# A fused Mamba, mixture-of-experts, attention and low-rank kernel: the next sequence's turned rows copied ahead of the last chunk's root, their norm dealt out over four chunks, and the first tap of the convolution on ScalarE

## The chip, the cores and the metric

The kernel runs on one core of a Trainium2 chip. The metric is device time in microseconds (us) for one execution, taken as the median of several runs. A profiled execution of the same kernel gives the trace; its own time stands beside its span in the table below.

## What is computed

The program has two layers over four sequences of 512 tokens with 512 features, all in fp32: a Mamba block, a mixture of experts, attention, and a routed low-rank layer. Each sublayer is added to the rows `xs`. The change lies in the Mamba block alone. For one sequence it is, cut to what matters:

```
x   = layernorm(u)                       # over 512 features, no weights
z, xBC, dt = split(x @ W_in.T)           # 1024, 1536, 16 columns
conv = conv_b
for k in range(4):                       # four taps, causal, per channel
    conv = conv + pad(xBC)[:, k:k + l, :] * conv_w[:, k]
xBC = silu(conv)
x, B, C = split(xBC)
dt  = softplus(dt + dt_bias)
y   = chunked_scan(x, dt, A, B, C, D)    # state carried from chunk to chunk
y   = y * silu(z)
y   = group_rms_norm(y) * norm_weight    # 8 groups of 128
u   = u + y @ W_out.T
```

## The kernel before, in words

`program` runs the stages one behind the other, each in a block of its own with its own semaphores; `mamba` is the first. There each of the five engines has a stream of instructions written out by hand in the order in which it must issue them; only semaphores tie the streams together. An instruction that waits holds everything behind it on its engine. Every engine runs `sequence(b)` for the four sequences (the first and the last unrolled, the two between in a loop), and within a sequence the work goes in this order.

**Rows in.** VectorE's `norm` (L318 to L333) makes the layernorm of four tiles of 128 tokens: four `bn_stats` (L323), four `bn_aggr` (L326), the variance plus epsilon (L328), a wait for ScalarE's `root` (L245), a reciprocal (L330) and four subtract-and-multiply instructions into `xn` (L332). TensorE turns each tile (L469, two PSUM banks in turn), ScalarE copies it to `xnT` (L261). The turn of tiles 2 and 3 waits for the copies of tiles 0 and 1.

**dt.** TensorE's L480 multiplies `xnT` into 16 columns per tile; VectorE makes the softplus from it (L345 to L361), with an exponential on ScalarE (L267). GpSimd then builds `V`, 128x2048, for the first chunk (L213).

**Convolution.** For each of 12 channel tiles, TensorE's L493 makes 512 tokens in PSUM (four banks in turn), ScalarE copies them to `raw` (L273, two buffers), VectorE makes the first tap as one multiply-and-add with bias (L368) and the other three by L371, and ScalarE applies Silu (L276, one tile late). Then TensorE turns the first four channel tiles back (L505), which waits for ScalarE's copies to `xB` (L285).

**Four chunks of 128 tokens.** In each, TensorE makes the gate z (L525), the segment sums (L534), small sums (L539), the products of B and C (L543); ScalarE makes Silu of z (L291) and the exponentials `E` (L300); GpSimd makes `xdt`, `xD` (L225) and the next chunk's `V` (L213), but no `V` behind the third chunk; VectorE masks the products into `Gm` (L385), multiplies `E` (L389), and so on to the group norm of y (L419 to L428), in whose middle ScalarE takes a square root (`group_root`, L247). The turn of the normed y (`turn_out`, L450) and the output projection (`project_out`, L457) of a chunk run one chunk late on TensorE; those of the last chunk run in the next sequence, behind its convolution.

**What crosses the boundary between sequences.** VectorE calls `norm(b + 1)` at the head of chunk 2 (`NORM_AT`, L380), so the next sequence's rows are ready early. TensorE turns them right behind the last chunk's L563. ScalarE, however, ends `sequence(b)` with `group_root(b, TPS - 1)` (L310) and only then comes to the copies L261 of the next sequence. That root waits for the group sums of the last chunk.

VectorE's dependent instructions go through `chain.done`, which lets the next one wait until the last has finished.

Of the kernel before, what the change touches and what calls it, by code (L numbers as in the profile page):

```python
# [17 lines left out]
ALU = mybir.AluOpType  # L18
ACT = mybir.ActivationFunctionType
# [3 lines left out]
SEQS, SEQ, D = 4, 512, 512  # L23
TPS = SEQ // P
TILES = SEQS * TPS
KD = D // P
LN_EPS = 1e-5
# [3 lines left out]
MT = CONV // P  # L31
# [53 lines left out]
def mamba(nc, io, xs, cst, tbl, zi):  # L85
# [3 lines left out]
    with ExitStack() as ctx:  # L89
        W_TILES = 4  # L90

        def sb(name, shape, dt=F32):
            return ctx.enter_context(nc.sbuf_tensor("a_" + name, shape, dt))
# [3 lines left out]
        def sem(name):  # L97
            sems.append(ctx.enter_context(nc.semaphore("a_" + name)))
            return sems[-1]
# [3 lines left out]
        cw = sb("cw", [P, MT, TAPS])  # L103
        cb = sb("cb", [P, MT])
        nw = sb("nw", [P, KI])
        hv = sb("hv", [P, 3, HEADS])
        st6 = sb("st6", [P, TPS, 6])
        mv = sb("mv", [P, TPS, 2])
        sd = sb("sd", [P, 3, TPS])
        xn = sb("xn", [P, TPS, D])  # L110
        xnT = sb("xnT", [P, KD, SEQ])
        raw = sb("raw", [P, 2, SEQ + TAPS - 1])
        acc = sb("acc", [P, 2, SEQ])
# [20 lines left out]
        cst_ld, tbl_ld, small_ld = sem("cst_ld"), sem("tbl_ld"), sem("small_ld")  # L134
        x0_ld, x_ld, dt_ld, z_ld = sem("x0_ld"), sem("x_ld"), sem("dt_ld"), sem("z_ld")
        xbc_ld = [sem(f"xbc_ld{i}") for i in range(MT // W_TILES)]
        prep = sem("prep")
        neg_a = sem("neg_a")
        w_out_ready = sem("w_out_ready")
        step = sem("step")  # L140
# [1 line left out]
        ln_var, ln_sd, xn_ready = sem("ln_var"), sem("ln_sd"), sem("xn_ready")  # L142
        xT_ps, xT_ready = sem("xT_ps"), sem("xT_ready")
        dt_ps, dt_abs, dt_exp, dA_ready = sem("dt_ps"), sem("dt_abs"), sem("dt_exp"), sem("dA_ready")
        xbc_ps, raw_ready, conv_done, xc_ready = sem("xbc_ps"), sem("raw_ready"), sem("conv_done"), sem("xc_ready")
# [13 lines left out]
        NORM_AT = 2  # L159
# [11 lines left out]
        def sequences(eng, one):  # L171

            one(0)
            with eng.Fori(1, SEQS - 1) as b:
                one(b)
            one(SEQS - 1)

        def is_at(b, place):
            return isinstance(b, int) and b == place
# [61 lines left out]
        @block.scalar  # L241
        def _(eng):
            def root(b):
                eng.wait_ge(ln_var, b + 1)
                eng.activation(sd[:, 1, :], sd[:, 0, :], ACT.Sqrt).then_inc(ln_sd, 1)  # L245

            def group_root(b, c):  # L247
                eng.wait_ge(gn_var, b * TPS + c + 1)
                eng.activation(gn[:, 2, :], gn[:, 1, :], ACT.Sqrt).then_inc(gn_sd, 1)

            def turned(b, c):

                for j in range(2):
                    eng.wait_ge(yT_ps, b * (2 * TPS) + 2 * c + j + 1)
                    eng.activation(yT[:, 4 * j:4 * j + 4, :], ps[:, 4 + j, :].rearrange("p (k n) -> p k n", k=4),
                                   ACT.Copy).then_inc(yT_ready, 1)

            def sequence(b):
                for t in range(TPS):
                    eng.wait_ge(xT_ps, b * TPS + t + 1)  # L260
                    eng.activation(xnT[:, :, chunk(t)], ps[:, 6 + t % 2, :].rearrange("p (k n) -> p k n", k=KD),  # L261
                                   ACT.Copy).then_inc(xT_ready, 1)
                if is_at(b, 0):
                    eng.wait_ge(small_ld, 7 * 16)
                    eng.activation(hv[:, 1, :], hv[:, 1, :], ACT.Exp).then_inc(neg_a, 1)
                eng.wait_ge(dt_abs, b + 1)
                eng.activation(sp[:, 2, :], sp[:, 1, :], ACT.Exp, scale=-1.0).then_inc(dt_exp, 1)  # L267
                for m in range(MT + 1):
                    if m < MT:
                        eng.wait_ge(xbc_ps, b * MT + m + 1)  # L270

                        eng.wait_ge(conv_done, b * MT + max(m - 1, 0))
                        eng.activation(raw[:, m % 2, TAPS - 1:], ps[:, 2 + m % 4, :], ACT.Copy).then_inc(raw_ready, 1)  # L273
                    if m >= 1:
                        eng.wait_ge(conv_done, b * MT + m)
                        eng.activation(xc[:, m - 1, :], acc[:, (m - 1) % 2, :], ACT.Silu).then_inc(xc_ready, 1)  # L276
                if is_at(b, 0):
                    for k in range(KI):
                        eng.activation(w_out[:, k, :], w_out[:, k, :], ACT.Copy, scale=nw[:, k:k + 1])\
                           .then_inc(w_out_ready, 1)  # L280
                else:
                    turned(b - 1, TPS - 1)
                for c in range(TPS):
                    eng.wait_ge(xb_ps, b * TPS + c + 1)
                    eng.activation(xB[:, c, :], ps[:, 6 + c % 2, :], ACT.Copy).then_inc(xb_ready, 1)  # L285
                for c in range(TPS):

                    eng.wait_ge(y_ready, b * TPS + max(c - 1, 0))
                    for j in range(2):
                        eng.wait_ge(z_ps, b * (2 * TPS) + 2 * c + j + 1)  # L290
                        eng.activation(zs[:, c % 2, 512 * j:512 * j + 512], ps[:, j, :], ACT.Silu).then_inc(z_ready, 1)  # L291
                    if c >= 1:
                        group_root(b, c - 1)
                    if c == NORM_AT and not is_at(b, SEQS - 1):
                        root(b + 1)

                    eng.wait_ge(yd_ps, b * TPS + c)
                    for j in range(4):
                        eng.wait_ge(seg_ps, b * (4 * TPS) + 4 * c + j + 1)
                        eng.activation(E[:, 4 * j:4 * j + 4, :], ps[:, 2 + j, :].rearrange("p (h l) -> p h l", h=4),  # L300
                                       ACT.Exp).then_inc(e_ready, 1)
                    eng.wait_ge(sums_ps, b * TPS + c + 1)

                    eng.wait_ge(yo_used, b * TPS + c)
                    eng.wait_ge(s_ready, b * TPS + c)
                    eng.activation(ex[:, :, :], ps[:, 1, 0:3 * HEADS].rearrange("p (a h) -> p a h", a=3),
                                   ACT.Exp).then_inc(ex_ready, 1)
                    if c >= 1:
                        turned(b, c - 1)
                group_root(b, TPS - 1)  # L310

            root(0)
            sequences(eng, sequence)
            turned(SEQS - 1, TPS - 1)

        @block.vector
        def _(eng):
            def norm(b, chain):  # L318
                eng.wait_ge(x0_ld, 16)
                if not is_at(b, 0):  # L320
                    eng.wait_ge(x_ld, 16)
                for t in range(TPS):
                    ins = eng.bn_stats(st6[:, t, :], xs[:, b * TPS + t, :])  # L323
                chain.done(ins)
                for t in range(TPS):
                    ins = eng.bn_aggr(mv[:, t, :], st6[:, t, :])  # L326
                chain.done(ins)
                eng.tensor_scalar(sd[:, 0, :], mv[:, :, 1], LN_EPS, None, ALU.add).then_inc(ln_var, 1)  # L328
                eng.wait_ge(ln_sd, b + 1)
                chain.done(eng.reciprocal(sd[:, 2, :], sd[:, 1, :]))  # L330
                for t in range(TPS):
                    eng.tensor_scalar(xn[:, t, :], xs[:, b * TPS + t, :], mv[:, t, 0:1], sd[:, 2, t:t + 1],  # L332
                                      ALU.subtract, ALU.mult).then_inc(xn_ready, 1)  # L333

            def add_out(b, c):
                eng.wait_ge(o_ps, b * TPS + c + 1)
# [2 lines left out]
            def sequence(b):  # L339
                chain = Steps(eng, step)  # L340
# [21 lines left out]
                                  ALU.mult).then_inc(dA_ready, 1)  # L362

                for m in range(MT):
                    eng.wait_ge(raw_ready, b * MT + m + 1)

                    eng.wait_ge(xc_ready, b * MT + max(m - 1, 0))
                    chain.done(eng.tensor_scalar(acc[:, m % 2, :], raw[:, m % 2, 0:SEQ], cw[:, m, 0:1], cb[:, m:m + 1],  # L368
                                                 ALU.mult, ALU.add))
                    for k in range(1, TAPS):  # L370
                        ins = eng.scalar_tensor_tensor(acc[:, m % 2, :], raw[:, m % 2, k:k + SEQ], cw[:, m, k:k + 1],  # L371
                                                       acc[:, m % 2, :], ALU.mult, ALU.add)
                        if k < TAPS - 1:
                            chain.done(ins)
                    ins.then_inc(conv_done, 1)
# [1 line left out]
                if not is_at(b, 0):  # L377
                    add_out(b - 1, TPS - 1)
                for c in range(TPS):
                    if c == NORM_AT and not is_at(b, SEQS - 1):  # L380
                        norm(b + 1, chain)

                    for j in range(2):
                        eng.wait_ge(g_ps, b * (2 * TPS) + 2 * c + j + 1)
# [48 lines left out]
            eng.memset(S[:, :, :], 0.0).then_inc(prep, 1)  # L433
            eng.memset(zi[:, :], 0)
            chain = Steps(eng, step)
            norm(0, chain)
            chain.clear()
            eng.wait_ge(neg_a, 1)
            eng.tensor_scalar(hv[:, 1, :], hv[:, 1, :], -1.0, None, ALU.mult).then_inc(prep, 1)
# [1841 lines left out]
```

## Time and profile before

| | |
|---|---|
| median of 3 runs | 3145.69 us (3142.33 to 3149.5) |
| the profiled execution's own time | 3143.35 us |
| its span, first to last instruction | 3141.6 us |
| mean granted TensorE clock | 0.944 of full speed |
| Mamba stage | from 0 to about 790 us of the span |

How to read it: the profile is of one execution on one core. PE is TensorE's matmuls, PEld its weight loads, DVE VectorE, ACT ScalarE, POOL GpSimd. An fp32 matmul is issued as two, so a product of 512 columns appears as two of them. A matmul's duration holds its pipeline, so the sum of durations is more than the busy time. The granted clock is in parts of 2.4 GHz: 0.5 is 1.2 GHz.

### The profile page before, as it was taken

What the parts mean: (1) busy time and instruction counts of PE and PEld (TensorE: products, weight loads), DVE (VectorE), ACT (ScalarE), POOL (GpSimd) and SP (SyncE); (2) the same over time, 40 slices, a digit from 0 to 9 for tenths busy, and PEclk for the clock granted to TensorE, in tenths of its full rate; (3) what the DMA queues carried; (4) which work ended last, traced back from release to release, by engine and by line L of the source; (5) the groups of instructions that cost most, each with busy time, mean ns of one, the idle gap of its engine ahead of it and who ended that gap; (6) DMA issues with size and microseconds to landing.
All of it is one profiled execution on the core that took longest, in us unless ns stands there. A gap on an engine that the chain in (4) does not pass through costs nothing. (4 is left out here: it accounts for less than half of the span.)

```text
span 3141.6 us, 40828 instructions
## 1 busy us (share of the span) xinstructions
PE 2848.4 (91%) x14418; PEld 2226.2 (71%) x14418; DVE 1585.4 (50%) x2955; ACT 1178.8 (38%) x2352; POOL 713.7 (23%) x687
## 2 busy tenths in 40 slices
PE   7989899898599979999999999559999999999798
PEld 3655546555477769999999999447777777777554
DVE  5555656645433334444444444136666656666432
ACT  3223222222212124444444444225555555555311
POOL 0422304223213321111111111245133133111000
PEclk9989989898698989999999999779999999999899
DMA  4000000000800046565565655467346255230000
GB/s 154 1 1 1 1 0 0 1 1 0 294 23 14 1 155 209 180 213 185 197 200 179 206 176 198 120 172 156 107 126 157 95 135 148 89 114 28 28 27 27
DMA packets 190751, 322.94 MB, mean 103 GB/s; under 512 B 33248, under 2 KB 83296, under 8 KB 190624
## 3 DMA queue, kind: packets, MB, share of 16 engines
q1 hardware_dynamic: 145056, 228.89, 22.1%
q0 software_dynamic: 27136, 58.84, 8.5%
q10 hardware_dynamic: 18432, 33.56, 2.8%
q8 instruction: 74, 1.21, 0.2%
q14 instruction: 53, 0.43, 0.0%
HBM read 240.99 MB, written 80.25 MB: 102 GB/s over the span
## 5 line engine op out<-in xcount | busy, mean ns | idle before, releaser
L1268 PE MATMUL e_ps<-e_w_hi,e_x_hi 128*128 128x352 f32 x1024 | 354.5, 346 | 0.0
L1270 PE MATMUL e_ps<-e_w_hi,e_x_lo 128*128 128x352 f32 x1024 | 332.6, 325 | 0.0
L1269 PE MATMUL e_ps<-e_w_lo,e_x_hi 128*128 128x352 f32 x1024 | 330.6, 323 | 0.0
L1599 ACT ACTIVATE t_pr<-t_ps,t_nb,t_rs 128x128 f32<-128x128 f32 (+3 forms) x256 | 156.8, 616 | 262.9 <-DVE t_nb L1709 262.5
L1138 ACT ACTIVATE e_x_hi<-e_ps 128x512 fp32r<-128x512 f32 x128 | 76.4, 597 | 321.6 <-PE e_ps L1261 321.6
L1269 PEld LDWEIGHTS e_ps<-e_w_lo,e_x_hi 128*128 128x128 f32 x1024 | 193.7, 189 | 0.0
L1268 PEld LDWEIGHTS e_ps<-e_w_hi,e_x_hi 128*128 128x128 f32 x1024 | 193.6, 189 | 0.0
L1270 PEld LDWEIGHTS e_ps<-e_w_hi,e_x_lo 128*128 128x128 f32 x1024 | 192.1, 188 | 0.0
L1843 PE MATMUL t_ps<-t_w_hi,t_x_hi 128*128 128x512 f32 (+1 forms) x512 | 181.6, 355 | 6.9 <-ACT t_qr L1564 5.3
L1903 PE MATMUL t_ps<-t_kT,t_qT 128*128 128x512 f32 (+3 forms) x512 | 177.3, 445 | 2.9 <-issue 2.9
L493 PE MATMUL a_ps<-a_xnT,a_w_in 128*128 128x512 f32 x384 | 173.9, 616 | 0.0
L1845 PE MATMUL t_ps<-t_w_hi,t_x_lo 128*128 128x512 f32 (+1 forms) x512 | 172.9, 338 | 0.0
L1844 PE MATMUL t_ps<-t_w_lo,t_x_hi 128*128 128x512 f32 (+1 forms) x512 | 172.5, 337 | 0.0
L1215 DVE TENSOR_TENSOR e_h_lo<-e_ps,e_h_hi 128x384 fp32r<-128x384 f32 x128 | 71.3, 557 | 191.3 <-ACT e_h_hi L1158 191.3
L1210 DVE TENSOR_TENSOR e_x_lo<-e_ps,e_x_hi 128x512 fp32r<-128x512 f32 x128 | 88.4, 691 | 156.2 <-ACT e_x_hi L1138 156.2
L1480 POOL DMA_INDIRECT xs<-expert_rows,t_gsp x96 | 150.8, 1570 | 31.3 <-issue 20.3
L1268 PE MATMUL e_ps<-e_w_hi,e_h_hi 128*128 128x512 f32 x384 | 151.8, 395 | 2.0 <-DVE e_h_lo L1215 2.0
L1270 PE MATMUL e_ps<-e_w_hi,e_h_lo 128*128 128x512 f32 x384 | 153.3, 399 | 0.0
L1269 PE MATMUL e_ps<-e_w_lo,e_h_hi 128*128 128x512 f32 x384 | 151.8, 395 | 0.0
L493 PEld LDWEIGHTS a_ps<-a_xnT,a_w_in 128*128 128x128 f32 x384 | 75.9, 199 | 94.9 <-issue 94.9
L1729 DVE TENSOR_TENSOR t_pT_lo<-t_ps,t_pT_hi 128x512 fp32r<-128x512 f32 (+1 forms) x176 | 112.2, 637 | 52.0 <-ACT t_pT_hi L1609 51.6
L1110 POOL DMA_INDIRECT e_xg<-xn_rows,e_idxp x128 | 122.5, 957 | 41.2 <-issue 29.6
(298 smaller groups left out, 6696.2 us busy)
## 6 DMA issues: line engine op xcount, KB each, us to landing
expert_rows<-e_yo ACTq DMA_DIRECT2D x128, 256.0 KB, 4.0
t_w_hi<-att_hi SPq DMA_DIRECT2D x32, 1024.0 KB, 6.3
t_w_lo<-att_lo SPq DMA_DIRECT2D x32, 1024.0 KB, 8.8
e_raw_g<-in_w_gate SPq DMA_DIRECT2D x32, 704.0 KB, 4.4
e_raw_u<-in_w_up SPq DMA_DIRECT2D x32, 704.0 KB
expert_rows<-r_zrow SPq DMA_DIRECT2D x2, 8192.0 KB, 43.8
e_raw_d<-in_w_down SPq DMA_DIRECT2D x32, 512.0 KB, 4.2
e_a_raw<-in_w_att SPq DMA_DIRECT2D x16, 640.0 KB, 9.2
```

Of the source, the lines that this page charges most:

```text
L493: mm = eng.matmul(ps[:, 2 + m % 4, :], w_in[:, k, c0:c0 + P], xnT[:, k, :], start=(k == 0), stop=(k == KD - 1))
L1110: eng.indirect_dma_start(xg[:, q, c, :], None, dr["xn"], bass.IndirectOffsetOnAxis(ap=idxp[:, q, c:c + 1], axis=0))\
L1268: eng.matmul(out, hi, w_hi[w][:, q, k, :], start=(k == 0), stop=False)
L1269: eng.matmul(out, hi, w_lo[w][:, q, k, :], start=False, stop=False)
L1270: mm = eng.matmul(out, lo, w_hi[w][:, q, k, :], start=False, stop=(k == ks - 1))
L1480: eng.indirect_dma_start(xs[:, b * TPS + t, :], None, dr["ye"], bass.IndirectOffsetOnAxis(ap=gsp[:, b * TPS + t, k:k + 1], axis=0), comput ...
L1599: ins = eng.activation(pr[:, (g * NU + u) % PRS, k * w:(k + 1) * w], ps[:, (g * NU + u) % 2, k * w:(k + 1) * w], ACT.Exp, bias=nb[:, c:c + 1],
L1729: eng.tensor_tensor(pT_lo[at].rearrange("p j h n -> p h j n"), ps[:, 2 + (g * NU + u) % 2, 0:nh * (i + 1) * P].rearrange("p (h j n) -> p h ...
L1843: eng.matmul(out, xh, wh, start=(k == 0), stop=False)
L1844: eng.matmul(out, xh, wl, start=False, stop=False)
L1845: mm = eng.matmul(out, xl, wh, start=False, stop=(k == ks - 1))
L1903: eng.matmul(ps[:, bank, k * w:(k + 1) * w], qT[:, par, h, chunk(i)], kT[:, par, 0:w], start=True, stop=False)
```

## The change

Three edits, all in `mamba`. On ScalarE, `group_root(b - 1, TPS - 1)` moves from the end of a sequence to behind the four copies to `xnT` of the next (and behind the loop for the last sequence). On VectorE, `norm` is cut into `stats` and `normal`, one tile each: the statistics of tiles 0 and 1 are made at the head of chunk 0, those of tiles 2 and 3 (and the variance) at the head of chunk 1, the normed tiles 0 and 1 at the head of chunk 2, and 2 and 3 at that of chunk 3. ScalarE's `root(b + 1)` stays in chunk 2. The first tap of the convolution becomes an Identity activation on ScalarE with bias and scale taken per channel, between the copy to `raw` and the Silu of the tile before; VectorE waits for it with a new semaphore, `tap_ready`.

```diff
@@ ScalarE
                     eng.activation(xnT[:, :, chunk(t)], ps[:, 6 + t % 2, :].rearrange("p (k n) -> p k n", k=KD),
                                    ACT.Copy).then_inc(xT_ready, 1)
+                if not is_at(b, 0):
+                    group_root(b - 1, TPS - 1)
...
                         eng.activation(raw[:, m % 2, TAPS - 1:], ps[:, 2 + m % 4, :], ACT.Copy).then_inc(raw_ready, 1)
+
+                        eng.wait_ge(raw_ready, b * MT + m + 1)
+                        eng.activation(acc[:, m % 2, :], raw[:, m % 2, 0:SEQ], ACT.Identity, bias=cb[:, m:m + 1],
+                                       scale=cw[:, m, 0:1]).then_inc(tap_ready, 1)
...
-                group_root(b, TPS - 1)
 
             root(0)
             sequences(eng, sequence)
+            group_root(SEQS - 1, TPS - 1)
             turned(SEQS - 1, TPS - 1)
@@ VectorE
-            def norm(b, chain):
-                eng.wait_ge(x0_ld, 16)
-                if not is_at(b, 0):
-                    eng.wait_ge(x_ld, 16)
-                for t in range(TPS):
-                    ins = eng.bn_stats(st6[:, t, :], xs[:, b * TPS + t, :])
-                chain.done(ins)
...
+            def stats(b, t, chain):
+                if t == 0:
+                    eng.wait_ge(x0_ld, 16)
+                    if not is_at(b, 0):
+                        eng.wait_ge(x_ld, 16)
+                chain.done(eng.bn_stats(st6[:, t, :], xs[:, b * TPS + t, :]))
+                chain.done(eng.bn_aggr(mv[:, t, :], st6[:, t, :]))
+                if t == TPS - 1:
+                    eng.tensor_scalar(sd[:, 0, :], mv[:, :, 1], LN_EPS, None, ALU.add).then_inc(ln_var, 1)
+
+            def normal(b, t, chain):
+                if t == 0:
+                    eng.wait_ge(ln_sd, b + 1)
+                    chain.done(eng.reciprocal(sd[:, 2, :], sd[:, 1, :]))
+                eng.tensor_scalar(xn[:, t, :], xs[:, b * TPS + t, :], mv[:, t, 0:1], sd[:, 2, t:t + 1],
+                                  ALU.subtract, ALU.mult).then_inc(xn_ready, 1)
...
                 for m in range(MT):
-                    eng.wait_ge(raw_ready, b * MT + m + 1)
-
-                    eng.wait_ge(xc_ready, b * MT + max(m - 1, 0))
-                    chain.done(eng.tensor_scalar(acc[:, m % 2, :], raw[:, m % 2, 0:SEQ], cw[:, m, 0:1], cb[:, m:m + 1],
-                                                 ALU.mult, ALU.add))
+                    eng.wait_ge(tap_ready, b * MT + m + 1)
...
                 for c in range(TPS):
-                    if c == NORM_AT and not is_at(b, SEQS - 1):
-                        norm(b + 1, chain)
+                    if not is_at(b, SEQS - 1):
+                        for t in ((0, 1), (2, 3), (), ())[c]:
+                            stats(b + 1, t, chain)
+                        for t in ((), (), (0, 1), (2, 3))[c]:
+                            normal(b + 1, t, chain)
```

## Rows read from the trace of the kernel before

**Rows 1.** The page's list of busy time, PE's row

```profile
PE 2848.4 (91%) x14418; PEld 2226.2 (71%) x14418; DVE 1585.4 (50%) x2955; ACT 1178.8 (38%) x2352; POOL 713.7 (23%) x687
```

**Rows 2.** PE's waits, first 800 us: total us, times, longest us

```profile
PE a_ps L469 <- ACT a_xnT L261: 27.4, 3, 9.3
PE a_ps L450 <- ACT a_E L300: 18.0, 9, 5.7
PE a_ps L505 <- ACT a_xB L285: 18.0, 4, 8.9
```

**Rows 3.** Timeline, sequence 0 into 1: start, us, engine, line, [idle before <- releaser]

```profile
194.05 1.04 PE L469 MATMUL a_ps<-cst,a_xn 128*128 128x128 f32 x8
...
203.21 0.21 ACT L249 ACTIVATE a_gn<-a_gn 128x8 f32<-128x8 f32 x1 [19.18 <-DVE a_gn L423]
...
204.14 1.94 PE L469 MATMUL a_ps<-cst,a_xn 128*128 128x128 f32 x8 [9.04 <-ACT a_xnT L261]
...
206.86 6.98 PE L480 MATMUL a_ps<-a_w_in,a_xnT 128*128 128x16 f32 x32 [0.78 <-ACT a_xnT L261]
...
213.88 0.22 DVE L345 TENSOR_TENSOR a_sp<-a_ps,a_hv 128x64 f32<-128x64 f32 x1 [8.96 <-PE a_ps L480]
```

**Rows 4.** TensorE's speed: one window (PEclk third from the end), then timeline rows

```profile
210.00:215.00 5.00, 5.00 (x20) 4.48 (x21) 0.84 (x5) 0.26 (x1) 0.00 (x0) 0.50 0.00 0
...
239.51 17.33 PE L493 MATMUL a_ps<-a_xnT,a_w_in 128*128 128x512 f32 x40
...
595.76 43.27 PE L493 MATMUL a_ps<-a_xnT,a_w_in 128*128 128x512 f32 x96
```

**Rows 5.** Chunks of 28.08 and with the norm: windows, sum of three (sequences 0 to 2)

```profile
706.60:734.68 28.08, 27.93 (x147) 19.13 (x146) 18.86 (x14) 8.51 (x13) 14.92 (x8) 1.00 0.00 1
...
sum 107.64, PE 90.56 PEld 64.00 DVE 69.49 ACT 26.46 POOL 44.77; mean PE 30.19 PEld 21.33 DVE 23.16 ACT 8.82 POOL 14.92
```

**Rows 6.** Timeline of sequence 1, chunks 0 and 1, around Gm

```profile
283.95 0.69 DVE L385 TENSOR_TENSOR a_Gm<-a_ps,cst 128x512 f32<-128x512 f32 x1 [12.49 <-PE a_ps L543]
...
304.32 4.38 POOL L213 TENSOR_TENSOR a_V<-a_dA,cst 128x2048 f32<-128x2048 f32 x1 [0.17 <-PE a_ps L534]
...
305.84 0.69 DVE L385 TENSOR_TENSOR a_Gm<-a_ps,cst 128x512 f32<-128x512 f32 x1 [0.61 <-PE a_ps L543]
...
307.78 1.95 PE L554 MATMUL a_ps<-a_S,a_xc 128*128 128x128 f32 x16
```

**Rows 7.** Timeline of sequence 1, chunk 2: the norm in one block

```profile
332.41 4.37 POOL L213 TENSOR_TENSOR a_V<-a_dA,cst 128x2048 f32<-128x2048 f32 x1 [0.18 <-PE a_ps L534]
...
333.23 2.46 DVE L323 BATCH_NORM_STATS2 a_st<-xs 128x6 f32 x4
...
336.14 0.66 DVE L328 TENSOR_SCALAR a_sd<-a_mv 128x4 f32<-128x4 f32 x1
...
337.29 1.91 DVE L332 TENSOR_SCALAR a_xn<-xs,a_mv,a_sd 128x512 f32 x4
...
340.47 1.97 PE L450 MATMUL a_ps<-cst,a_sq 128*128 128x128 f32 x8 [5.69 <-ACT a_E L300]
```

**Rows 8.** Timeline of sequence 1, convolution: its first tile, its last tile

```profile
218.79 3.60 POOL L213 TENSOR_TENSOR a_V<-a_dA,cst 128x2048 f32<-128x2048 f32 x1 [18.33 <-DVE a_dA L361]
...
219.74 2.93 DVE L368 TENSOR_SCALAR a_acc<-a_raw,a_cw,a_cb 128x512 f32<-128x512 f32 x1 [1.20 <-ACT a_raw L273]
...
256.88 0.60 ACT L273 ACTIVATE a_raw<-a_ps 128x512 f32<-128x512 f32 x1 [2.32 <-PE a_ps L493]
...
258.10 2.33 DVE L371 SCALAR_TENSOR_TENSOR a_acc<-a_raw,a_cw,a_acc 128x512 f32<-128x512 f32 x3
```

**Rows 9.** ACT's groups of the first 800 us by line: count, busy us, mean ns

```profile
L276 ACT ACTIVATE a_xc<-a_acc 128x512 f32<-128x512 f32 x48 | 30.1, 626 | 37.4 <-DVE a_acc L371 37.4
...
L276 ACT ACT_TABLE_LOAD x4 | 5.1, 1283 | 0.1
...
L279 ACT ACTIVATE a_w_out<-a_w_out,a_nw 128x512 f32<-128x512 f32 x8 | 5.0, 706 | 0.0
```

More of the change, by code:

```diff
@@ L136, in mamba @@
         xbc_ld = [sem(f"xbc_ld{i}") for i in range(MT // W_TILES)]
-        prep = sem("prep")
+        prep, tap_ready = sem("prep"), sem("tap_ready")
         neg_a = sem("neg_a")
@@ L317, in _ @@
         def _(eng):
-            def norm(b, chain):
-                eng.wait_ge(x0_ld, 16)
-                if not is_at(b, 0):
-                    eng.wait_ge(x_ld, 16)
-                for t in range(TPS):
-                    ins = eng.bn_stats(st6[:, t, :], xs[:, b * TPS + t, :])
-                chain.done(ins)
[L325 to L333, printed above, removed]
+            def stats(b, t, chain):
[13 more added lines that the diff above has]
+                                  ALU.subtract, ALU.mult).then_inc(xn_ready, 1)
             def add_out(b, c):
@@ L435, in _ @@
             chain = Steps(eng, step)
-            norm(0, chain)
+            for t in range(TPS):
+                stats(0, t, chain)
+            for t in range(TPS):
+                normal(0, t, chain)
             chain.clear()
```

## The prediction, as put on record

> **What bounds the kernel now.** I read the list of busy time first: TensorE is busy for 91% of the span [rows 1], so time is won only where it stands idle or runs slowly. The change touches the Mamba stage alone, the first 790 us, so the next view is who TensorE waited for there. Three waits matter [rows 2]: L469, the turn of the next sequence's rows, three times for a copy, 27.4 us; L450, nine times for `E`, 18.0 us, where three of 5.7 us make 17.1; and L505, four times for `xB`, 18.0 us. The timeline then shows what each hangs on.
>
> At the end of a sequence [rows 3] TensorE turns the first two tiles by 195.1 and then waits 9.04 us for the copies. ScalarE has nothing to do meanwhile: it has sat idle 19.18 us ahead of the last chunk's root, which runs at 203.21. The copies stand behind it. The boundary occurs three times. When TensorE comes back it is slow: the granted clock is 0.50, the lower level of 1.2 GHz, right through dt [rows 4], and the convolution starts on that level too.
>
> In chunk 2 of a sequence the norm stands as one block on VectorE ahead of `Gm`, and ScalarE's `root(b + 1)`, ahead of `E`, waits for the block's variance; so TensorE stands 5.69 us ahead of L450 [rows 7]. What the block costs in all can be read without a model, since the last sequence has no norm: its chunk 2 takes 28.08 us, and those of sequences 0 to 2 take 107.64 together [rows 5]. The excess is 107.64 - 84.24 = 23.4 us, of which 17.1 is standing and 6.3 the lower clock behind it.
>
> **Part 1, the copies ahead of the root.** Removed: the 9 us. With the root out of the way, copies of 0.6 us follow the turns: tile 0 is turned at 194.6, its copy ends about 195.3, tile 2 is turned by 195.9, tile 3 by 196.4, and the last copy ends about 197.2. L480 then starts at 197.25 and not at 206.86: 9.6 us. The root itself loses nothing, since its input comes only at 203.2 and its table load fits between. What is late next is VectorE: it is free at 204.92 (213.88 less its idle 8.96 [rows 3]) and so starts the softplus 8.96 us earlier. TensorE doesn't wait for that: the convolution has four banks, so up to 14 us of matmuls (four tiles of eight at 0.433 each [rows 4], 3.47 a tile) run ahead of the first copy to `raw`. The first tap of VectorE is held by `V`, as L368 was for 2.93 us [rows 8]; from then on VectorE needs some 2.4 us a tile against TensorE's 3.47 and has caught up by about the eighth tile.
>
> The clock is the open term. At least: dt and the start of the convolution stay on the lower level, 9.6 us in all. At most: all runs at 2.4 GHz, so that L480's 6.98 becomes half, 3.5 won, and the convolution's 43.27 becomes 96 x 0.433 = 41.6, 1.7 won: 14.8. I take dt as fast, since no break of several us is left ahead of it, and the convolution's start as slow as now, since seven us of dt never brought the clock up: 13.1 a boundary, three times **39.3** (28.8 to 44.4).
>
> **Part 2, the norm in pieces.** Removed: the 23.4 us. Put back: pieces at the head of each chunk.
> - Chunk 0: two `bn_stats` and two `bn_aggr`, under 2 us, go into the 12.49 us in which VectorE waits for L543 [rows 6]: nothing. Without that cover they would cost their 2 us.
> - Chunk 1: VectorE is free at 305.23 (305.84 less 0.61). Two `bn_stats` of 0.62 (the block's four took 2.46, beside `V` [rows 7]) and two `bn_aggr`, each with its wait, take 1.8 us; then comes L328. In the block it took 0.66 for 128x4 and ended at 336.80, when `V` on GpSimd ended at 336.78: I read it as held by `V`. In chunk 1 `V` ends at 308.70 [rows 6], so `Gm` starts there and ends two times 0.69 later, and L554 starts at about 310.15 instead of 307.78: 2.4 us of standing. Least: L328 not held, 0.7.
> - Chunk 2: here the first normed tile meets `V` (332.41 to 336.78). L332 of the trace ran behind `V`, so nothing shows the pair. L368 has the same form (fp32, 128x512, a channel's two scalars) and ended at 222.67, where `V` ended at 222.39 [rows 8]. Held like it, L332 ends at 337.06, the second tile at 337.5, `Gm` at 338.9, and L554 starts at 339.0. Without a norm it would start 3.46 behind `V`, as in chunk 1 [rows 6], at 335.87: 3.1 us. Least: nothing, if L332 runs beside `V`.
> - Chunk 3: two tiles, 1.0 us, against 0.61 of VectorE's idle time and some slack of TensorE; GpSimd makes no `V` here. Nothing, or 0.1; if something did run beside it, some 3.
> - The root now finds its variance ready, and `E` goes out at once. This is where the 5.69 go.
>
> Three times 2.4 + 3.1 is 16.5. The clock behind the new 3.1 us may fall or not: between none of the 6.3 and all of it, I take half, 3.2. Left: 23.4 - 16.5 - 3.2 = **3.7** (0.6 to 21.3).
>
> **Part 3, the first tap on ScalarE.** It takes 48 instructions of 0.55 us off VectorE, some 28 us with their hand-offs, but in the convolution TensorE sets the pace at 3.47 us a tile and VectorE waits; so nothing is won there. Were TensorE quicker than VectorE, each tile would win 0.58. ScalarE gets copy, tap and Silu: 0.60 + 0.71 + 0.63 = 1.94 a tile, which fits (the tap taken as L279, an activation from SBUF with a scale per channel, the Silu as L276 [rows 9]). Only the last tile shows: its chain from the copy at 256.88 to the end of the taps at 260.43 [rows 8] grows by the tap's 0.71 against 0.55, 0.15 us, and TensorE's L505 waits for what is behind. Four times: **-0.6** (0 if the tap overlaps the copy before it, -1.2 if the hand-offs double it).
>
> The rule that speaks against this part is in the Trainium skill, ScalarE: Activation LUTs, Rules for kernel authors: plain adds and multiplies belong on VectorE. The same page (What ACT_TABLE_LOAD costs) adds about 93 ns for each operand taken per channel, so this tap, with two, would by an estimate take 0.80; the sum would then lose another 0.4 us. No run here shows that price yet.
>
> **The sum.** 39.3 + 3.7 - 0.6 = 42.4 won; 3143.35 - 42.4 = 3101 us, against the profiled execution's own time, which lies 2.3 us under the median of the runs.
>
> **The rivals.**
> - *The pieces aren't held by GpSimd.* Part 2 then pays three times 0.7 and no clock: 23.4 - 2.1 = 21.3, and the time is 3143.35 - 39.3 - 21.3 + 0.6 = 3083. Against it stand L328 and L368, both ending with `V`. Chance 0.13.
> - *The clock stays low.* dt starts early but on 1.2 GHz as now, and each break of 3.1 us in chunk 2 costs the clock as the 5.69 did: 28.8 + 0.6 - 0.6 = 28.8 won, 3114 us. For it: in all four sequences dt ran at the lower level from end to end. Against it: each time the clock had fallen before. Chance 0.22.
> - *Slower: the Identity needs its own table.* ScalarE then loads a table ahead of each tap and each Silu, 1.28 us each [rows 9]: 1.94 + 2.57 = 4.5 a tile, 1.04 over TensorE's 3.47, 48 times 50 us. The price decides once it passes the 42.4 won: 3101 + 50 = 3151. Against it: L276 loaded four times in all, so the Copy that alternates with it stays in Silu's table; but Identity is nowhere in this trace. Chance 0.04. By the Trainium skill (ScalarE: Activation LUTs, Table sets: the hidden batching unit) identity stands in every set, so no load would come; the four loads of Silu agree for Copy.
> - *The change doesn't do what it says.* TensorE wins nothing at the boundary, because it next waits for the first copies to `raw` as long as it now waits for `xnT`; part 2 alone is left, 3143.35 - 3.1 = 3140. Four banks of cover speak against it. Chance 0.03.
>
> **How the numbers follow.** The forecast has the remaining 0.58. The range takes in the second rival above and, nearly, the first: 3085 to 3116. A measurement of this kernel can tell about 0.2%, 6.3 us, from no change (three runs spread over 0.23%). Faster by more than that are the forecast and the first two rivals, 0.93; the fourth is no change, 0.03; the third is slower by 0.25%, 0.04.
>
> **What would show it right or wrong.** In the profile after: L469's wait for L261 gone and L480 some 10 us behind the last L563, with its duration, 3.5 or 7, telling the clock; L328 of chunk 1 ending with `V`, and the first L332 of chunk 2 lasting some 3 us; L450 of chunk 2 without a wait for `E`, and instead L554 standing 2.4 and 3.1 us for `Gm` in chunks 1 and 2; one table load for Silu in each convolution, and L493 without gaps. The prediction is wrong if L493 shows waits for `raw`, if table loads appear by the dozen, or if the pieces run beside `V` unhindered.

## The result and the profile after

The change takes 3101.02 us (median of 4 runs, 3098.94 to 3106.38) against 3144.01 for the kernel before (3138.92 to 3149.5): a ratio of 0.9868, interval 0.9852 to 0.9883. A second series gave 3100.89, ratio 0.9870 (0.9849 to 0.9892). The profiled execution is the slowest of its four, 3106.38 us with a span of 3104.6. In it the last projection of the Mamba stage ends at 750.92 us; in the profile of before it ended at 784.55. So 33.6 us of the 37.0 between the two spans lie in that stage.

Who TensorE waited for in the stage, first 760 us of the changed kernel (total us, times, longest us):

```profile
PE a_ps L513 <- ACT a_xB L291: 18.1, 4, 8.1
PE a_ps L562 <- DVE a_Gm L390: 14.0, 6, 2.7
...
PE a_ps L458 <- ACT a_E L306: 1.5, 8, 0.3
PE a_ps L477 <- ACT a_xnT L261: 1.0, 3, 0.3
```

Against [rows 2]: the wait for the copies fell from 27.4 to 1.0 us, that of the turn of y for `E` from 18.0 to 1.5, and a new one has come, six times for `Gm` at L562 (L554 of before), 14.0 us. The wait for `xB` (L513, L505 of before) comes to 18.1 us as before (18.0): some 0.3 us more at each boundary, and less in sequence 0 (8.1 instead of 8.9).

The boundary from sequence 0 to 1, in order of time (start, us, engine, line):

```profile
191.45 1.04 PE L477 MATMUL a_ps<-cst,a_xn 128*128 128x128 f32 x8
192.09 1.09 ACT L261 ACTIVATE a_xnT<-a_ps 128x512 f32<-128x512 f32 x2 [11.97 <-PE a_ps L477]
192.83 1.12 PE L477 MATMUL a_ps<-cst,a_xn 128*128 128x128 f32 x8 [0.34 <-ACT a_xnT L261]
...
194.73 4.76 PE L488 MATMUL a_ps<-a_w_in,a_xnT 128*128 128x16 f32 x32 [0.78 <-ACT a_xnT L261]
199.34 43.75 PE L501 MATMUL a_ps<-a_xnT,a_w_in 128*128 128x512 f32 x96
...
200.63 0.21 ACT L249 ACTIVATE a_gn<-a_gn 128x8 f32<-128x8 f32 x1 [4.75 <-DVE a_gn L428]
...
202.25 0.22 DVE L351 TENSOR_TENSOR a_sp<-a_ps,a_hv 128x64 f32<-128x64 f32 x1
```

The copies now follow the turns, and dt (L488) starts 3.28 us behind the first turn, where it took 12.81 before [rows 3]. The root (L249) loses nothing by its new place: it runs 9.18 us behind the first turn, and ran 9.16 behind it before. VectorE's softplus (L351) follows as soon as VectorE is done with the last chunk. TensorE's clock through the same stretch (each row a window; PEclk is the third number from the end):

```profile
191.45:194.73 3.28, 2.16 (x18) 1.67 (x18) 2.13 (x2) 2.31 (x5) 1.63 (x1) 1.00 0.02 5
194.73:199.34 4.61, 4.61 (x33) 4.61 (x33) 1.39 (x2) 1.16 (x1) 3.08 (x2) 0.76 0.00 0
199.34:203.00 3.66, 3.66 (x6) 1.59 (x7) 3.12 (x7) 1.73 (x3) 0.00 (x0) 0.50 0.00 0
```

dt starts on the upper level, 2.4 GHz, and the clock falls on its way; the convolution starts on 1.2 GHz, as before.

Chunks 1 and 2 of sequence 1, around the pieces of the norm:

```profile
293.76 4.38 POOL L213 TENSOR_TENSOR a_V<-a_dA,cst 128x2048 f32<-128x2048 f32 x1 [0.17 <-PE a_ps L542]
...
295.66 0.69 DVE L329 BATCH_NORM_STATS2 a_st<-xs 128x6 f32 x1 [0.16 <-DVE a_mv L330]
...
296.60 1.57 DVE L332 TENSOR_SCALAR a_sd<-a_mv 128x4 f32<-128x4 f32 x1
...
299.42 3.67 PE L562 MATMUL a_ps<-a_S,a_xc 128*128 128x128 f32 x16 [2.02 <-DVE a_Gm L390]
...
325.77 4.38 POOL L213 TENSOR_TENSOR a_V<-a_dA,cst 128x2048 f32<-128x2048 f32 x1 [0.17 <-PE a_ps L542]
326.81 4.08 DVE L338 TENSOR_SCALAR a_xn<-xs,a_mv,a_sd 128x512 f32 x2
...
332.14 2.05 PE L562 MATMUL a_ps<-a_S,a_xc 128*128 128x128 f32 x16 [2.65 <-DVE a_Gm L390]
```

L332, 128 by 4 elements, lasts 1.57 us and ends at 298.17, as `V` ends at 298.14. The two tiles L338 last 4.08 together and end at 330.89, some 0.7 behind the end of `V` at 330.15; a tile alone takes half a microsecond (four took 1.91 [rows 7]). TensorE stands 2.02 and 2.65 us for it.

The end of the convolution, sequence 1:

```profile
243.76 0.82 ACT L278 ACTIVATE a_acc<-a_raw,a_cb,a_cw 128x512 f32<-128x512 f32 x1
...
246.97 0.63 ACT L282 ACTIVATE a_xc<-a_acc 128x512 f32<-128x512 f32 x1 [1.87 <-DVE a_acc L373]
...
249.11 1.97 PE L513 MATMUL a_ps<-cst,a_xc 128*128 128x128 f32 x8 [3.28 <-ACT a_xB L291]
250.87 9.19 PE L465 MATMUL a_ps<-a_w_out,a_yT 128*128 128x512 f32 x16
```

And ScalarE's groups of the convolution, in the first 760 us (count, busy us, mean ns):

```profile
L278 ACT ACTIVATE a_acc<-a_raw,a_cb,a_cw 128x512 f32<-128x512 f32 x48 | 39.1, 814 | 1.6
...
L282 ACT ACT_TABLE_LOAD x4 | 5.1, 1283 | 0.1
```

The tap takes 0.81 us and no table of its own: four loads, as before [rows 9]. TensorE waits 3.28 us, and then L465 takes 9.19 us where it takes 7.03 on the upper level.

The whole stage is an account of stretches between starts on TensorE's timeline: the boundary (first turn of x to first turn of y behind the convolution), the tail (from there to the gate's first matmul), then the chunks. Summed over the sequences named, in us:

| stretch | before | after | again | part 1 | part 2 | part 3 | no tap |
|---|---|---|---|---|---|---|---|
| boundary, sequences 1 to 3 | 191.87 | 155.52 | 157.17 | 157.23 | 191.13 | 192.06 | 157.17 |
| tail, sequences 1 to 3 | 46.48 | 51.52 | 50.13 | 46.89 | 46.20 | 49.74 | 46.26 |
| chunk 1, sequences 0 to 2 | 84.27 | 94.39 | 94.42 | 84.29 | 94.41 | 84.27 | 91.14 |
| chunk 2, sequences 0 to 2 | 107.64 | 94.97 | 93.29 | 109.07 | 94.96 | 108.00 | 93.28 |
| end of the stage | 784.55 | 750.92 | 746.54 | 752.71 | 781.15 | 787.66 | 745.37 |

From before to after: 36.35 - 5.04 - 10.12 + 12.67 = 33.86 won, less 0.24 in sequence 0, is the 33.6. Chunk 0 of sequences 1 to 3, chunk 3 and sequence 3 without its boundary and tail are the same to 0.03 us. The columns behind "after" are the experiments.

### The profile page after: what moved, and what is told of

It reads as the page before. It is cut to its first block and busy times, and to the rows that moved or that the text cites. A ratio compares the mean times of both kernels' runs of the same rounds, so it can differ in the third digit from the quotient of the medians.

```text
span 3104.6 us, 40784 instructions
## 1 busy us (share of the span) xinstructions
PE 2841.0 (92%) x14418; PEld 2215.0 (71%) x14418; DVE 1571.6 (51%) x2907; ACT 1217.5 (39%) x2400; POOL 716.8 (23%) x687
## 5 line engine op out<-in xcount | busy, mean ns | idle before, releaser
L1488 POOL DMA_INDIRECT xs<-expert_rows,t_gsp x96 | 150.8, 1570 | 31.1 <-issue 20.3
L373 DVE SCALAR_TENSOR_TENSOR a_acc<-a_raw,a_cw,a_acc 128x512 f32<-128x512 f32 x144 | 119.9, 841 | 34.9 <-ACT a_acc L278 31.5
```

The lines of the kernel that those rows point to most:

```text
L1488: eng.indirect_dma_start(xs[:, b * TPS + t, :], None, dr["ye"], bass.IndirectOffsetOnAxis(ap=gsp[:, b * TPS + t, k:k + 1], axis=0), comput ...
```

## The experiments

**The change once more** (no edit).

> The changed kernel once more, for a second profile. Theory (all the gain lies in the Mamba stage, and executions differ by where the clock falls in it): the ratio to before stays within 0.985 to 0.989, the last L465 of the Mamba stage ends between 742 and 753 us of the span, and the stages behind it take 2353 to 2358 us as before. Rival (some of the gain lies behind the Mamba stage): the stage ends at 751 again and the stages behind it are 6 us or more shorter than the 2357 of before.

Measured: 3100.89 us, ratio 0.9870; the stage ends at 746.54, and 2350.9 us lie behind it. So the theory holds in the first two numbers, and the third is under its band, 6.1 us less than the 2357.05 of before, as the rival had it. The two executions of one kernel differ by 4.4 us in the stage alone: 3.0 in sequence 0 ahead of its chunk 1, 1.7 in one chunk 2 (32.78 against 31.10) and 1.4 in the tails (one took 15.75 instead of 17.25), less 1.65 at the boundaries. In the chunks 1 a long one (32.0 instead of 30.4) only moved from one sequence to another. This made a second profile of the kernel before necessary as well:

> The kernel before once more, for a second profile of it. Theory (the gain lies in the Mamba stage alone): its Mamba stage ends at 781 to 788 us, and the stages behind it take 2350 to 2357 us, as in the changed kernel (2351 and 2354). Rival (some of the gain lies behind): 2357 or more behind the stage again.

Measured: the stage ends at 786.18, and 2357.0 us lie behind it, as in the first profile of before (2357.05). The ten other profiles, the one with the small `V` aside, have 2350.9 to 2354.1 there, and among them are part 3 alone, whose stage is no shorter than that of before, and part 2. Neither theory is borne out cleanly: some 3 us of the difference between the spans lie behind the Mamba stage, where no line was changed. The traces show where the clock differs there: from 200 to 220 us behind the end of the stage TensorE is busy throughout, with a granted clock of 0.90 in both profiles of before and 0.99 and 0.98 in the two of the change. Why it does so in one and not in the other stays open.

**Part 1 alone.**

```diff
+                if not is_at(b, 0):
+                    group_root(b - 1, TPS - 1)
...
-                group_root(b, TPS - 1)
```

> Part 1 alone: the last chunk's root moved behind the copies of the next sequence's rows; norm in one block and first tap on VectorE as before. Forecast term: 39.3 us won, 28.8 at the least. Theory after the first profile: 36 us, L480 starting 9.6 us earlier in each of the three boundaries, no wait of L493 for the copies to raw although the first tap is then held by V on VectorE. Rival (the tap on ScalarE is needed for part 1 to pay): L493 shows waits in its first tiles and under 30 us are won.

Measured: 3107.11 us, ratio 0.9884 (0.9863 to 0.9905). The boundaries give 191.87 - 157.23 = 34.6 us, and at none of the three do the 96 matmuls of the convolution wait for a copy. The first 45 of them at the first boundary of part 1 (L495 is L493 of before):

```profile
203.21 22.20 PE L495 MATMUL a_ps<-a_xnT,a_w_in 128*128 128x512 f32 x45
```

And VectorE's taps in the same timeline:

```profile
211.66 5.55 DVE L373 SCALAR_TENSOR_TENSOR a_acc<-a_raw,a_cw,a_acc 128x512 f32<-128x512 f32 x3
217.13 0.54 DVE L370 TENSOR_SCALAR a_acc<-a_raw,a_cw,a_cb 128x512 f32<-128x512 f32 x1
```

The three later taps of the first tile take 5.55 us instead of 2.33, held by `V`, and the convolution runs on without a gap: the rival is out, and part 1 needs no help from the others.

**Part 2 alone.** The edit is that of VectorE's `norm` in the change, without the rest.

> Part 2 alone: the norm of the next sequence in pieces over the four chunks; root and first tap as before. Forecast term: 3.7 us won (0.6 to 21.3). Theory (the pieces are held by V on GpSimd): L332 in chunk 1 lasts about 1.5 us and the first L332-like normed tile of chunk 2 about 3.5, chunk 1 takes 30 to 32 us and chunk 2 31 to 33 in sequences 0 to 2, in all 0 to 6 us won. Rival (spreading hides the norm): chunks 1 and 2 both at 28 to 29 us, 18 us or more won.

Measured: 3134.41 us, ratio 0.9977 (0.9966 to 0.9988). Chunk 1 grows by 10.14 us in three sequences and chunk 2 shrinks by 12.68: 2.5 won, as in the changed kernel. Spreading moves the wait more than it removes it. The time fell by some 7 us; in the profile the stage is 3.4 us shorter and what lies behind it 3.8, so the larger part lies where no norm was moved.

**Part 3 alone.** The edit is the tap on ScalarE, without the rest.

> Part 3 alone: the first tap of the convolution on ScalarE; root and norm as before. Forecast term: 0.6 us lost. Theory (TensorE sets the pace of the convolution, and only the last tile shows): L505's wait for xB grows by 0.27 us in sequences 1 to 3, the tap takes 0.81 us, within 4 us of the kernel before, lost rather than won if the clock falls more often in that wait. Rival (VectorE's relief shortens the stage): 8 us or more won, with a shorter convolution per sequence.

Measured: 3142.21 us, ratio 0.9996 (0.9985 to 1.0007): no difference that can be told. The boundaries, which hold the convolution, take 192.06 against 191.87, and the tails 49.74 against 46.48. The rival is out: VectorE's relief is worth nothing there. In this profile the stage ends 3.1 us later than in that of before, and 3.5 us less lie behind it, so the equal times hide a small loss in the tails.

**The change without the tap.**

```diff
-                        eng.wait_ge(raw_ready, b * MT + m + 1)
-                        eng.activation(acc[:, m % 2, :], raw[:, m % 2, 0:SEQ], ACT.Identity, bias=cb[:, m:m + 1],
-                                       scale=cw[:, m, 0:1]).then_inc(tap_ready, 1)
...
-                    eng.wait_ge(tap_ready, b * MT + m + 1)
+                    eng.wait_ge(raw_ready, b * MT + m + 1)
+                    eng.wait_ge(xc_ready, b * MT + max(m - 1, 0))
+                    chain.done(eng.tensor_scalar(acc[:, m % 2, :], raw[:, m % 2, 0:SEQ], cw[:, m, 0:1], cb[:, m:m + 1],
+                                                 ALU.mult, ALU.add))
```

> The changed kernel with the first tap back on VectorE: parts 1 and 2 alone. Theory (the tap on ScalarE only lengthens the wait of L505 at the end of the convolution, and the clock falls in it more often): that wait is 3.0 us again and not 3.3, the stretch from the end of the convolution to the gate's first matmul sums to 46 to 47 us over sequences 1 to 3 instead of 50 to 51.5, and the time is 0 to 5 us under that of the change. Rival (VectorE needs the relief once the root is out of the way): L493 shows waits, and the time is 5 us or more above that of the change.

Measured: 3101.96 us, ratio 0.9874 (0.9850 to 0.9899), the same as the change. Its tail, sequence 1:

```profile
252.59 1.97 PE L513 MATMUL a_ps<-cst,a_xc 128*128 128x128 f32 x8 [3.01 <-ACT a_xB L287]
254.35 7.71 PE L465 MATMUL a_ps<-a_w_out,a_yT 128*128 128x512 f32 x16
```

The wait is 3.01 again and the tails sum to 46.26, inside the band; the clock falls here too, but comes back sooner (7.71 against 9.19). The gain of 0 to 5 us doesn't show in the time, whose interval is some 15 us wide. Nor does every execution with the tap pay as much: two kernels below that keep it, the small `V` and the norm in chunk 0, have tails of 47.09 and 47.27.

**Who holds the pieces.**

```diff
+                    H = HEADS if c < 2 else 1
-                    eng.tensor_tensor(V[:, :, :], spread(dA[:, c, :].unsqueeze(2), [P, HEADS, P]),
-                                      spread(after.unsqueeze(1), [P, HEADS, P]), ALU.mult).then_inc(v_ready, 1)
+                    eng.tensor_tensor(V[:, 0:H, :], spread(dA[:, c, 0:H].unsqueeze(2), [P, H, P]),
+                                      spread(after.unsqueeze(1), [P, H, P]), ALU.mult).then_inc(v_ready, 1)
```

> The changed kernel with V of chunks 2 and 3 made for one head of sixteen, so that GpSimd has almost nothing to do at the heads of chunks 1 and 2; the segment sums of the other heads in those chunks are then made from the V of an earlier chunk. Theory (the pieces are held by V): the variance's instruction falls from 1.5 to about 0.2 us, the first normed tile of chunk 2 from 3.5 to about 0.55, the wait of the matmuls behind Gm falls from 2.0 to about 0.8 in chunk 1 and from 2.65 to nothing in chunk 2, and the time is 10 to 16 us under that of the change. Rival (they wait for something else, their own semaphores or the number of instructions): these durations and waits stay.

Its chunks 1 and 2 of sequence 1 (the first tells how short `V` has become):

```profile
285.99 1.17 POOL L214 TENSOR_TENSOR a_V<-a_dA,cst 128x128 f32<-128x128 f32 x1 [0.17 <-PE a_ps L543]
...
288.82 0.17 DVE L333 TENSOR_SCALAR a_sd<-a_mv 128x4 f32<-128x4 f32 x1
...
290.27 2.05 PE L563 MATMUL a_ps<-a_S,a_xc 128*128 128x128 f32 x16 [0.66 <-DVE a_Gm L391]
...
316.03 1.00 DVE L339 TENSOR_SCALAR a_xn<-xs,a_mv,a_sd 128x512 f32 x2
...
318.54 1.95 PE L563 MATMUL a_ps<-a_S,a_xc 128*128 128x128 f32 x16
```

The variance's instruction falls from 1.57 to 0.17 us, the two normed tiles from 4.08 to 1.00, TensorE's waits from 2.02 and 2.65 to 0.66 and nothing. So the pieces were held by `V`: no semaphore and no instruction of VectorE was changed. One execution gave 3074.96 us, 26 under the change where 10 to 16 were expected. Chunks 1 and 2 explain 18.0 of it (189.4 to 171.4); the 2346.6 us behind the stage come with other data, as this kernel leaves out fifteen of the sixteen heads of `V` in two chunks. Its time as a whole is therefore no measure of the norm.

**The norm where GpSimd is idle.**

```diff
+                    if c == 0 and not is_at(b, SEQS - 1):
+                        root(b + 1)
                     eng.wait_ge(y_ready, b * TPS + max(c - 1, 0))
...
-                    if c == NORM_AT and not is_at(b, SEQS - 1):
-                        root(b + 1)
...
-                        for t in ((0, 1), (2, 3), (), ())[c]:
-                            stats(b + 1, t, chain)
-                        for t in ((), (), (0, 1), (2, 3))[c]:
-                            normal(b + 1, t, chain)
+                    if c == 0 and not is_at(b, SEQS - 1):
+                        for t in range(TPS):
+                            stats(b + 1, t, chain)
+                        for t in range(TPS):
+                            normal(b + 1, t, chain)
```

> The changed kernel with all of the next sequence's norm at the head of chunk 0, and its root ahead of chunk 0's gate, where VectorE waits 10 to 13 us and GpSimd makes no V. Theory: chunks 1 and 2 both take 28.1 us in every sequence, chunk 0 stays at 22.0, 20 us under the change: 3080. Rival (the root's table load delays the gate's Silu, and the norm what follows): chunk 0 grows by 2 us or more in sequences 0 to 2, and less than 15 us are won.

Measured: 3082.77 us, ratio 0.9811 (0.9786 to 0.9835). All of chunks 1 and 2 take 28.08 to 28.10, chunk 0 stays at 21.96. Chunk 0 of sequence 1 in its timeline:

```profile
255.75 0.20 ACT L245 ACTIVATE a_sd<-a_sd 128x4 f32<-128x4 f32 x1 [10.79 <-DVE a_sd L332]
...
256.20 1.91 DVE L338 TENSOR_SCALAR a_xn<-xs,a_mv,a_sd 128x512 f32 x4
...
263.98 0.69 DVE L390 TENSOR_TENSOR a_Gm<-a_ps,cst 128x512 f32<-128x512 f32 x1 [5.87 <-PE a_ps L551]
```

All four tiles take 1.91 us, and VectorE still waits 5.87 us for TensorE afterwards.

**The order at the end of the convolution.**

```diff
+                    if m == MT:
+                        if not is_at(b, 0):
+                            turned(b - 1, TPS - 1)
+                        copy_xb(b, 0)
+                        copy_xb(b, 1)
                     if m >= 1:
                         eng.wait_ge(conv_done, b * MT + m)
                         eng.activation(xc[:, m - 1, :], acc[:, (m - 1) % 2, :], ACT.Silu).then_inc(xc_ready, 1)
...
-                else:
-                    turned(b - 1, TPS - 1)
-                for c in range(TPS):
-                    eng.wait_ge(xb_ps, b * TPS + c + 1)
-                    eng.activation(xB[:, c, :], ps[:, 6 + c % 2, :], ACT.Copy).then_inc(xb_ready, 1)
+                copy_xb(b, 2)
+                copy_xb(b, 3)
```

Here `copy_xb` is the wait and the copy that were written out in the loop.

> The changed kernel with ScalarE's order at the end of the convolution turned: the copies of the last chunk's turned y and the first two copies to xB ahead of the last Silu, which waits for VectorE. Theory (L505's 3.3 us are a matter of order, and the clock falls in them): the wait shrinks to about 1 us, the clock stays up, the stretch from the end of the convolution to the gate's first matmul falls from 17.2 to 12 to 13 us in sequences 1 to 3, 12 to 16 us in all under the change. Rival (the wait moves to the output projection or to the gate, which need the last Silu anyway): under 5 us won.

Measured: 3087.46 us, ratio 0.9828 (0.9807 to 0.9849). The tails go from 51.52 to 11.80 + 11.81 + 11.78 = 35.39. Sequence 1:

```profile
245.49 1.15 PE L519 MATMUL a_ps<-cst,a_xc 128*128 128x128 f32 x8 [0.77 <-ACT a_xB L260]
246.47 7.03 PE L471 MATMUL a_ps<-a_w_out,a_yT 128*128 128x512 f32 x16
```

A wait of 0.77 us instead of 3.28, and the clock stays up: 2.5 of the 5.4 us a tail are standing, the rest is the clock.

**All of it together.** Added to the two before: in sequence 0 the eight scalings of `w_out` (L279 of before) go one to a tile into the convolution.

```diff
+                    if is_at(b, 0) and 2 <= m < 2 + KI:
+                        k = m - 2
+                        eng.activation(w_out[:, k, :], w_out[:, k, :], ACT.Copy, scale=nw[:, k:k + 1])\
+                           .then_inc(w_out_ready, 1)
```

> The changed kernel with the whole norm at the head of chunk 0, ScalarE's order at the end of the convolution turned, and in sequence 0 the eight scalings of the output weights dealt out over the convolution's tiles instead of standing behind them. Theory (three separate waits of TensorE, which add up): 18 for the norm, 14 for the order, 8 to 12 for the scalings under the change, about 3060. Rival (they share a cover, or a faster TensorE makes VectorE or ScalarE late): under 30 us in all, 3071 or more, with a wait of L493's successor for raw or of the gate for the last Silu.

Measured: 3062.48 us (3060.66 to 3072.01), ratio 0.9750 (0.9729 to 0.9771), the fastest version here together with the next. The waits add up, 38.5 us under the change where some 41 were expected; by difference between the medians the scalings give 6.7, not 8 to 12. In sequence 0 a successor is late after all: the gate (L539) waits 2.66 us for ScalarE's copies to `xB`. At the three boundaries none is.

> The same with the first tap back on VectorE. Theory (the tap on ScalarE wins nothing anywhere, and its 0.8 us stands in the short wait of L505 that is left): that wait goes from 0.8 to about 0 in each sequence, the time is the same within what can be measured or up to 4 us less. Rival (with every other wait gone the tap's relief of VectorE pays): 5 us or more above the kernel with the tap on ScalarE, with L493 waiting for raw.

Measured: 3063.45 us, ratio 0.9746 (0.9727 to 0.9765): the same. In sequence 1 L520 waits 0.36 us instead of 0.77, not quite nothing. With or without its neighbours, the tap on ScalarE is not worth anything that can be told.

## Why the prediction came out as it did

- **The total** was 42.4 us under the profiled execution's own time; measured are 43.0 between the medians, 33.6 in the stage between the two profiles and 786.18 - 746.54 = 39.6 between the second two. The agreement to a microsecond is luck: all three terms were too favourable (together 33.9 in the first profile), some 3 us came from behind the stage, and the rest is the spread between executions.
- **Part 1** was put at 39.3 (28.8 to 44.4) and won 36.35, 34.7 in the second profile, 34.6 alone. The mechanism is as forecast: the wait gone, dt 9.5 us earlier, the root no later, VectorE late for nobody, and L493 without a wait at the boundaries, in part 1 alone although taps of the first tile wait for `V`. The step that was mis-sized is dt "as fast": it took 4.76, 4.90 and 3.72 us, not 3.5, since the clock fell within it twice; these 2.9 us are the whole difference. The rival with a low clock didn't come: none of the three took 7 us.
- **Part 2** was put at 3.7 and won 2.55. That the pieces are held by `V` was read from two instructions of the kernel before (L328 and L368), and the small `V` showed it. The rival of unhindered pieces is out. That the sum is so near is in part luck, as two sizes were off in opposite ways. The standing was 2.02 and 2.65 us, where 2.4 and 3.1 were forecast: 14.0 in all instead of 16.5. And the clock cost 4.9 us instead of 3.2: it fell behind the short wait in chunk 1 in two of three (32.0 us instead of 30.4), which the prediction hadn't charged, while in chunk 2, where it had charged the 3.2, it fell once (32.78 instead of 31.1).
- **Part 3** was put at -0.6 and its tails lost 5.0. The step that failed is the sum: it counted 0.15 us for the longer chain and nothing for the clock behind it. The tap took 0.81 us and not 0.71, the wait grew by 0.27 a tail, 0.8 in all; the other 4.2 is the clock, which in this execution fell at all three tails and came back late; before, it fell at two. The part's own runs say 0 within 0.1%, and without the tap the tails are back at 46.3, but two other kernels that have it show some 47, so most of the 5.0 is no fixed price of the tap. The estimate of 0.80 us worked out from the price per operand in the Trainium skill (ScalarE: Activation LUTs, What ACT_TABLE_LOAD costs) agrees with the 0.814 measured, and it was a better guess than the row.
- **The slower rival**, a table for Identity, didn't come: four loads of Silu's table. The Trainium skill (ScalarE: Activation LUTs, Table sets: the hidden batching unit) has identity in every set, and this trace agrees for the set of Silu.
- **VectorE and GpSimd.** `bn_stats` ran beside `V` in 0.69 us, while the subtract-and-multiply and even the 128x4 addition waited until it was done. The Trainium skill (GPSIMD Engine Reference, Key points) names the sort: the two share their SBUF interfaces, and contend where a VectorE instruction runs in a 2-port mode or has two inputs in SBUF. The runs agree that the two contend: 0.17 us for the addition without `V`, 1.57 with it. In which mode an instruction ran, no run here shows.
- **Two slips in the working** change nothing. The second rival's 28.8 us give 3115, not 3114, and L480 "some 10 us behind the last L563" should read 10 us earlier than before: it starts 3.1 us behind it.

## What to carry to other kernels

Before a block is spread thin, look at what the engine beside it does at each new place: here the pieces of a norm cost some 10 us in chunk 1 and as much in chunk 2, summed over three sequences, next to a GpSimd instruction, and the whole norm costs nothing in chunk 0. Look next for a wait that stands at the head of another's queue without needing to, as the last chunk's root and the last Silu did: turning the order cost no work and won 35 and 14 us. And a wait of TensorE is to be priced with the clock behind it; at the tails that came to 2.9 us for each 2.5 us of standing that was removed.

## What was not expected of the hardware

TensorE's clock fell within dt, where it was listed as busy for 4.61 of 4.61 us: 1.00 in the window before, 0.76 in this, 0.50 in the next. And it fell, or didn't, at the same places of the same program from one execution to the next: a tail of 3.28 us of standing took 15.75 or 17.2 us, a chunk with 2.02 us of standing 30.4 (clock 1.00) or 32.0 (0.95). It fell without a long wait, too: in the profile of all three together, chunk 0 of sequence 3 took 24.50 us instead of 21.96 and fell to 0.50 on its way, though the longest wait of TensorE in it was 0.83 us. Why is open. All this puts a floor of some microseconds under what one profile can say of a term.
